# Two-layer interaction kernel: another inner index for GpSimd's weighting, and other places for a chunk, a copy and the first tiles

**Trace summary.** The page is one execution under the profiler, slowest core; times in us unless marked ns, Lnnn a source line. Parts: engine busy times, 40 slices in busy tenths (PEclk is TensorE's granted clock), DMA queues, the critical chain, the costliest instruction groups (busy, mean ns, idle before and its releaser), DMA issues.

```text
span 2700.0 us, 106198 instructions
## 1 busy us (share of the span) xinstructions
PE 2604.8 (96%) x35456; PEld 2185.0 (81%) x35456; DVE 2069.4 (77%) x2577; ACT 1741.3 (64%) x4097; POOL 2086.8 (77%) x1729
## 2 busy tenths in 40 slices
PE   4999999999999999999999999999999999999899
PEld 3788888888888888888888888888888888888689
DVE  6778788788878788887878888887878888887620
ACT  2767666666667666666667666666666666666522
POOL 7788888888888888888888888888888888888100
PEclk8999999999999999999999999999999999999999
DMA  4322222222222222222222222222222222223295
GB/s 138 112 54 58 57 55 58 51 63 49 58 56 56 57 57 58 49 64 51 57 56 57 57 55 58 51 63 50 58 57 56 57 56 59 49 64 90 47 231 111
DMA packets 420895, 178.20 MB, mean 66 GB/s; under 512 B 343152, under 2 KB 419952, under 8 KB 420080
## 3 DMA queue, kind: packets, MB, share of 16 engines
q1 hardware_dynamic: 420848, 177.55, 28.5%
HBM read 96.59 MB, written 80.77 MB: 66 GB/s over the span
## 4 chain that ended last, share of the span: by engine, by line
PE 92%; ACT 3%; DVE 2%; issue 2%; POOL 1%; ACTq 0%; DMA 0%; SPq 0%; POOLq 0%; DVEq 0%
PE psM L426 22%; PE psS L372 17%; PE psA L356 16%; PE psZ L399 13%; PE psB L384 10%; PE psM L418 7%; PE psA L452 3%; PE psZ L404 3%; ACT E L586 2%; PE psS L437 1%; PE psM L467 1%; DVE E L856 1%; POOL arg L703 0%; DVE psS L841 0%; ACT o L603 0%
## 5 line engine op out<-in xcount | busy, mean ns | idle before, releaser
L586 ACT ACTIVATE E<-psA 128x400 f32<-128x400 f32 x2560 | 1170.3, 514 | 788.2 <-PE psA L356 788.0
L856 DVE TENSOR_TENSOR E<-E,psB 128x2000 f32<-128x2000 f32 x512 | 1140.1, 2227 | 263.3 <-PE psB L384 262.9
L356 PE MATMUL psA<-q_st,a_diag 128*128 128x200 bf16 x5120 | 704.7, 252 | 42.3 <-ACT E L586 42.2
L426 PE MATMUL psM<-cw_sb,y0T 124*128 124x200 f32 (+1 forms) x3328 | 743.3, 344 | 0.0
L356 PEld LDWEIGHTS psA<-q_st,a_diag 128*128 128x128 bf16 x5120 | 497.6, 119 | 158.6 <-ACT E L586 73.1
L426 PEld LDWEIGHTS psM<-cw_sb,y0T 124*128 124x128 f32 (+1 forms) x3328 | 534.2, 191 | 15.5
L372 PE MATMUL psS<-E,ones_f 128*32 128x200 f32 x10240 | 485.4, 334 | 0.8 <-ACT E L586 0.8
L737 POOL TENSOR_TENSOR arg<-arg,s 128x1600 f32<-128x1600 f32 x124 | 451.5, 3641 | 9.7
L735 POOL TENSOR_TENSOR arg<-arg,rec 128x1600 f32<-128x1600 f32 x124 | 357.1, 2880 | 98.9 <-DVE rec L814 98.9
L399 PE MATMUL psZ<-E,v_st 128*32 128x200 f32 x8192 | 393.4, 332 | 0.0
L372 PEld LDWEIGHTS psS<-E,ones_f 128*32 128x32 f32 x10240 | 307.4, 109 | 103.1 <-ACT E L586 1.3
(11 more groups left out here) (49 smaller groups left out, 2131.2 us busy)
## 6 DMA issues: line engine op xcount, KB each, us to landing
q_st<-q_parts SPq DMA_DIRECT2D x256, 200.0 KB, 3.6
a_diag<-a_parts SPq DMA_DIRECT2D x2048, 3.8 KB
q_parts<-q_out SPq DMA_DIRECT2D x128, 250.0 KB, 2.0
E<-z_dram SPq DMA_DIRECT2D x64, 250.0 KB, 9.4
q_parts<-q_out SPq DMA_DIRECT2D x128, 100.0 KB, 2.0
z_dram<-zS SPq DMA_DIRECT2D x512, 25.0 KB, 1.5
out<-ks SPq DMA_DIRECT2D x512, 0.8 KB
z_dram<-zS SPq DMA_DIRECT2D x512, 12.5 KB, 1.4
```

What stands on the lines that cost most here:

```text
L356: mm = nc.tensor.matmul(psA[:, bank, j * G:(j + 1) * G], a_diag[:, s, u, :, fa], q_st[:, s, u, :], start=True, stop=True)
L426: mm = nc.tensor.matmul(psM[:, 0, 0:J], y0T[0:n, c, :], cw0_sb[0:n, c, :], start=i == 0, stop=i == NCH0 - 1)
L586: nc.scalar.activation(E[:, e, c // 2, (c % 2) * 2 * G:(c % 2 + 1) * 2 * G], psA[:, ARG_BANK[c], 0:2 * G], ACT.Exp).then_inc(exp_done, 1)
L856: v.tensor_tensor(x, x, psB[:, 0:2 * G].unsqueeze(1).to_broadcast((P, FA, 2 * G)), ALU.mult).then_inc(norm_done, 1)
```

**Starting point.**

- median time: 2702.81 us
- profiled execution: 2701.74 us, its span 2700.0 us
- TensorE matmul busy: 2604.8 us (96%)
- VectorE, GpSimd, ScalarE busy: 2069.4, 2086.8, 1741.3 us
- GpSimd, arguments weighted by v (L737): 124 x 3641 ns
- GpSimd, arguments weighted by the reciprocal (L735): 124 x 2880 ns
- weight loads of argument chunks that waited for an exponential, from 400 to 2400 us: 102 times, 53.0 us
- GpSimd waiting for ScalarE's casts of q (L729), from 400 to 2400 us: 102 times, 220.1 us

**Task.**

```
res = inputs                                  # (B, 40, K)
for wq, wk, wv, cw in two layers:
    phi   = einsum('bfk,bgk->bkfg', inputs * wk, res * wq)
    alpha = softmax(phi, axis=2)              # over f
    x     = alpha * (inputs * wv).transpose(0, 2, 1)[:, :, :, None]
    out   = einsum('bkc,cj->bjk', x.reshape(B, K, -1), cw[0])
    res   = out
return concatenate(outs, axis=1).sum(axis=-1)
```

**Modification.** GpSimd's second multiplication walks a tile with g as the inner index, in steps of 40 elements, and v is then the operand that stays constant over the inner index. In the second half of a tile the tenth chunk stands directly behind the ninth, ahead of the last piece of layer 0's product, and ScalarE copies the output of layer 0 behind the tenth exponential instead of ahead of it. In the first half the tenth chunk stands ahead of a spread instead of behind it. In the tiles that fill the pipeline GpSimd makes layer 0's arguments ahead of the differences of q, and for t = -2 ScalarE does layer 0's exponential in the second half.

```diff
+def exp_first(t):
+    return starts(t) and t != -2
...
 # TensorE, last_chunks (second half)
                         if ends(t):
                             first_rounds(2)
-                        chunks(8)
+                        chunks(8, 9)
                         if live(T):
                             l0_product(T, 11, NCH0)
-                        chunks(9)
...
 # TensorE, first half
                         chunks(8)
                         if live(T):
                             l0_product(T, 2, 4)
+                        chunks(9)
                         if live(t - 1):
                             spread(t - 1, 0, 1)
                         if ends(t):
                             first_rounds(1)
-                        chunks(9)
                         if live(T):
                             l0_product(T, 4, 5)
...
 # ScalarE
-                    if h == (0 if starts(t) else 1) and live(t + 4):
+                    if h == (0 if exp_first(t) else 1) and live(t + 4):
                         exp0(t + 4, s)
...
-                        chunks(3, 4, 5, 6, 7, 8)
+                        chunks(3, 4, 5, 6, 7, 8, 9)
                         if live(T):
                             out_copy(T)
-                        chunks(9)
...
 # GpSimd, weight0
-                nc.gpsimd.tensor_tensor(a3, a3, s0[:, s, 2].unsqueeze(1).to_broadcast((P, F, F)), ALU.mult).then_inc(y0_done, 1)
+                af = arg0[:, s].rearrange("p (g f) -> p f g", f=F)
+                nc.gpsimd.tensor_tensor(af, af, s0[:, s, 2].unsqueeze(2).to_broadcast((P, F, F)), ALU.mult).then_inc(y0_done, 1)
...
 # GpSimd, body
                 if live(t):
                     build_v(t, s)
+                if starts(t) and live(t + 5):
+                    args0(t + 5, 1 - s)
                 if live(t + 2):
                     q_diff(t + 2, s, 0)
...
                 if live(t + 2):
                     q_diff(t + 2, s, 1)
-                if starts(t) and live(t + 5):
-                    args0(t + 5, 1 - s)
```

**Outcome.** The kernel now needs 2.4% less time.

The changed kernel takes 2637.15 us (median of 4 runs, 2637.07 to 2637.33) against 2702.67 us beside it: a ratio of 0.9756, 95% interval 0.9741 to 0.977. That is 65.5 us less. The span of the profiled execution fell from 2700.0 to 2635.4 us.

The account below looks back on a forecast made before the run. TensorE was taken to bound the loop. The terms 2702.8 - 57 (border) + 10 (VectorE) - 5 (start) gave 2651 us; as some wait may remain, the forecast was 2655 us, range 2637 to 2684 us.

Parts of the forecast that it names:

- the border: Between two tiles: both last chunks together end their exponentials near 1001.2, not 1001.7; 0.45 us x 126, or 57 us back.
- ScalarE's output copy: At the tile border: the 0.33 us copy ahead of the last exponential leaves the third chunk's weight load idle 0.52 us.
- allowance of some us for waiting: Whole kernel: some of the wait may remain, so 2655 us was said instead of the summed 2651 us.
- the first half's move: First half of a tile: a spread behind a chunk costs VectorE some 0.17 us; charged 0.15 us x 64, or 10 us.
- TensorE's one regular wait: In the loop: TensorE is busy in nearly every slice and waits regularly only at the border of two tiles.
- The charge: Tiles that also take bounds, every second one: VectorE has no slack before the next spread; 0.15 us x 64, or 10 us.
- the weighting: GpSimd's 3.64 us multiplication by v: may fall towards 2.9 us without gain; up to about 1.6 us slower is hidden.
- The start: Pipeline fill: a layer 0 exponential waited 5.17 us for GpSimd; the new order gives back about 5 us, once.

**Why the prediction was right about the border and too small in its gain.**

The main cause of the outcome is the border of two tiles. The third chunk of a tile needs the PSUM bank of the tenth chunk before it, and that chunk's exponential came late; TensorE's weight load for the third chunk sat idle 0.52 us in each tile. The border's two edits alone (on TensorE the tenth chunk ahead of layer 0's product, on ScalarE the output copy behind the tenth exponential) brought the kernel to 2640.4 us, against 2700.8 us beside it: 60.4 of the 65.5 us.

- **Which part was late.** The prediction laid the wait on ScalarE's output copy (0.33 us) ahead of the last exponential, and counted on both moves. With the copy's move alone the kernel took 2694.7 us, with the chunk's alone 2723.7 us, and with both 2640.4 us. Two things delayed the exponential side by side, the copy on ScalarE and its own chunk behind the product on TensorE; taking one away left the other.
- **Size at the border.** Forecast 0.45 us in a tile, or 57 us, with an allowance of some us for waiting that might remain; measured from trace to trace 0.49 us, or 62 us over 126 tiles, and no such waiting was left in the loop. At this place the idle time of the weight loads (0.52 us) was nearer to the gain than that of the matmuls (0.31 us); at the spread that waits in the changed kernel it was not, as 0.30 us of idle weight loads there cost 0.17 us. The Trainium skill states in "Perfetto Trace Analysis", section "Identifying the Most-Contended Engine", that the busy share of matmuls is not a good measure of how close a kernel is to the hardware's limit, because pipelined instructions look smaller in the trace; the share of peak arithmetic and the busy share of the weight loads are to be used instead. This case agrees in that the busy time of matmuls changed with the same work: 35,456 matmuls were busy for 2604.8 us before and 2577.8 us after, while the weight loads' busy time went from 2185.0 to 2183.1 us.
- **The step that failed: the first half's move was entered as a cost alone.** The forecast named the border as TensorE's one regular wait, charged 10 us for a spread that now comes behind a chunk in the first half, and saw no gain there. But the third chunk of the second half waits in the same way for the tenth chunk of the first: its weight load was idle for 0.097 us in each tile. With the tenth chunk earlier this wait is gone, six weight loads there take 0.63 instead of 0.71 us, and 0.09 us in each tile, or 11 us, came back. With this move undone the kernel took 2640.0 us and all tiles 19.11 us; with it they took 19.02 and 19.19 us in turn, and the kernel 2637.15 us. So the move was about even, not a loss.
- **The charge itself was right.** The forecast said 0.15 us in every second tile, those in which VectorE also takes bounds (a maximum and a minimum, 0.3 us together); measured were 0.17 us. With the bounds behind the third of VectorE's four multiplications of a tile the wait was gone, all tiles took 19.02 us, and the kernel 2626.1 us.
- **GpSimd.** The forecast had the weighting between 2.9 us and a slowdown that stays hidden up to 1.6 us. It went from 3641 to 3934 ns: a constant inner operand with unit steps takes 2880 ns (the weighting by the reciprocal), and the steps of 40 elements take more than that saves. As TensorE waits for it only once, at its first tile (1.58 instead of 0.86 us), it cost nothing that shows: the border's edits alone took 2640.4 us without the new index, and the whole change without the first half's move 2640.0 us with it. The Trainium skill's page "GPSIMD Engine Reference", section "7. Performance pitfalls for Q7 kernels", states some 50% more per element for kernels on GpSimd's Q7 cores that read in steps of over 8 bytes; an estimate from it is 1.5 x 2880 = 4320 ns, and the trace has 3934 ns, or 37% more, with reads and writes in such steps.
- **The start.** Forecast 5 us less; measured 0.1 us less at the first sums of layer 1, and 0.35 us less in the mean of three kernels with the new start than of four without it. An exponential of layer 0 that had waited 5.17 us for GpSimd ran 2.2 us earlier, but q was stored 6.8 us later, as GpSimd made its differences behind the arguments, and a cast then held ScalarE for 7.85 us.

The terms measured are -62 at the border, -11 at the middle of the tiles, +10 for VectorE and 0 at the start: -63 us of the 65.5 us, where the 0.49, 0.09 and 0.17 us are read from single tiles. The forecast's 47.8 us lacked the 11 us and about 5 us at the border, and its allowance of 4 us; the 5 us at the start made up for a part. Of the 64.6 us between the two profiled executions, 0.6 us come before VectorE's first reciprocal of layer 1, 63.0 us in the 124 tiles behind it, and 1.0 us in the last three tiles; what shortened those wasn't looked into.

**What to carry to other kernels.**

When a buffer comes free late, follow all that stands ahead of its last reader on every engine: here a copy on ScalarE and a product on TensorE hid behind each other, and only both moves together paid. Look for the same dependency at every place where the order repeats, and count a reordering's gain there as well as its cost. A reordering also uses up the slack of other engines: with a spread moved behind a chunk and the border shortened, two instructions of 0.3 us together on VectorE that had been free cost about 10 us, until they were put behind the work that TensorE waits for.

**What the runs showed of the hardware.**

A row of two bf16 matmuls of 200 columns shows 0.34 us, but putting it ahead of other work moved that by 0.17 us only (a copy's wait went from 0.20 to 0.37 us). GpSimd's elementwise multiplication of 128x1600 took 2.88 us with one operand constant over the inner index and unit steps, 3.64 us with that operand varying over it, and 3.93 us with a constant one but steps of 160 bytes. GpSimd's small subtraction of 128x80 (L722) averaged 431 ns in the changed kernel's loop and 345 ns before, and 380 ns with the border's edits alone; why wasn't looked into.
